# Skip term of a state-space layer by a diagonal matrix on TensorE, another order in front of its scan, and two norms in halves with roots on ScalarE

### Which function is being tuned?

```python
x = silu(conv(einsum('bld,ed->bel', ctx, in_proj_w)) + conv_b)     # u
dt_low, Bm, Cm = split(einsum('bdl,ed->bel', x, x_proj_w))
dt = softplus(einsum('brl,dr->bdl', dt_low, dt_proj_w) + dt_proj_b)
A = -exp(A_log)                                                    # 256 channels x 16 states
def step(state, inp):
    d, b, c, u = inp
    state = state * exp(d[..., None] * A) + (d * u)[..., None] * b[:, None, :]
    return (state, einsum('bdn,bn->bd', state, c))
y = scan(step)
y = y + D[None, :, None] * x                                       # the skip term
y = y * silu(z)                                                    # z = layernorm(x_in)
x = x_in + swapaxes(y, 1, 2)
x = x + moe0(layernorm(x))                                         # the norm behind the layer
...
h = x + attention(rmsnorm(x, norm1_w))
out = h + moe(rmsnorm(h, norm2_w))                                 # the norm ahead of the sparse layer
```

### Which lines change?

- The skip term D*x is no longer a VectorE pass (`with_skip`) but a matmul of u with a diagonal matrix of D (`skips`), which opens the accumulation in PSUM ahead of the first `add` of each channel half. The gate then reads the sum from PSUM, and for the first channel half stands one step earlier.
- In front, TensorE does `project(1)` ahead of key/value round 4, whose two halves go behind it and behind `step_size(1)`; ScalarE copies round 4 out behind the second logarithm. The logarithm takes 1 + e by its bias; `1 + e` of the second half is made by VectorE instead of GpSimd, and `remainder` waits for the logarithm.
- The additions to x at the layer's end move into the norm behind it, which now works in halves, with the root as ScalarE's exp(-ln(v)/2), followed by one refining step on VectorE (`norm_halves_act`). The norm ahead of the sparse layer is made the same way. Three loads of ScalarE's tables are written out. `norm` is dropped.

```diff
@@ -474,6 +516,7 @@
     bc_parts = ra.take(TOK, dt=BF16)
     sel = ra.take(NS, P, dt=BF16)
     A = ra.take(E2 * NS)
+    skips = ra.take(E2, P)
     hC = ra.take(2, TOK)
     c_row = ra.take(3, TOK)
     bc = ra.take(TOK, rows=2 * NS)
@@ -570,15 +613,16 @@
         pe.wait_ge(s["m_kv_copied"], 1)
         pe.wait_ge(s["m_u"], 1)
         project(0)
-        kv_round(4)
         pe.wait_ge(s["m_u"], 2)
         project(1).then_inc(s["m_dtlow_psum"], 1)
+        kv_round(4, range(0, 2))
         pe.wait_ge(s["m_kv_copied"], 4)
         pe.wait_ge(s["m_dtlow"], 1)
         step_size(0)
         pe.wait_ge(s["m_less"], 1)
         take_off(0)
         step_size(1)
+        kv_round(4, range(2, 4))
         take_off(1)
         for r in range(5, AHEAD):
             kv_round(r)
@@ -592,22 +636,29 @@
                 pe.matmul(g.bank(B_BANK + half), sel[0:96, k % NS, :], bc_parts[0:96, half * HALF:(half + 1) * HALF],
                           start=True, stop=True).then_inc(s["m_b"], 1)
 
+        def skip_over(j):
+            pe.wait_ge(s["m_made"], 4)
+            pe.wait_ge(*((s["m_hc"], 1), (s["m_gated"], 1))[j])
+            for half in range(2):
+                pe.matmul(g.bank(Y_BANK + half), skips[:, j, :], u[:, j, half * HALF:(half + 1) * HALF],
+                          start=True, stop=False, skip_group_check=True)
+
         def add(k):
+            if k % NS == 0:
+                skip_over(k // NS)
             for half in range(2):
                 if k == STEPS - 1 and half:
                     pe.wait_ge(s["m_products"], 2 * STEPS + 1)
                 else:
                     pe.wait_ge(s["m_hc"], k + 1 + (half if k == STEPS - 2 else k // (STEPS - 1)))
-                if k == NS:
-                    pe.wait_ge(s["m_gated"], 1)
                 pe.matmul(g.bank(Y_BANK + half), g.ident, hC[:, k % 2, half * HALF:(half + 1) * HALF],
-                          start=(k % NS == 0), stop=(k % NS == NS - 1), skip_group_check=True).then_inc(s["m_added"], 1)
+                          start=False, stop=(k % NS == NS - 1), skip_group_check=True).then_inc(s["m_added"], 1)
 
         def back(j):
-            pe.wait_ge(s["m_gated"], 2 + j)
+            pe.wait_ge(s["m_gated"], 1 + j)
             for i in range(NT):
                 if j and i == NT // 2:
-                    pe.wait_ge(s["m_gated"], 4)
+                    pe.wait_ge(s["m_gated"], 3)
                 b, r = i // 2, i % 2
                 ins = pe.transpose(g.ps[:, 4 * HALF + i * D + j * P:4 * HALF + i * D + (j + 1) * P],
                                    dtu[:, j, b * S + r * P:b * S + (r + 1) * P], g.ident)
@@ -651,7 +702,7 @@
 
         act.wait_ge(s["m_weights"], 48)
         act.activation(A, a_log, ACT.Exp).then_inc(s["m_aexp"], 1)
-        act.wait_ge(s["m_pad"], 2)
+        act.wait_ge(s["m_made"], 2)
         for b in range(4):
             j, n = b // 2, b % 2
             act.wait_ge(s["m_x1"], b + 1)
@@ -663,7 +714,6 @@
         act.wait_ge(s["m_conv"], 2)
         act.activation(th[:, 1, :], dt[:, 1, :], ACT.Tanh).then_inc(s["m_th"], 1)
         kv_out(3)
-        kv_out(4)
         act.preload_act_table_set(LN_EXP)
         split = lambda k: act.copy(bc_parts[2 * NS * k:2 * NS * (k + 1), :], g.ps[0:2 * NS, 4 * HALF:6 * HALF]).then_inc(s["m_bc_parts"], 1)
         act.wait_ge(s["m_dtlow_psum"], 1)
@@ -680,14 +730,13 @@
             act.activation(e[:, j, :], e[:, j, :], ACT.Exp, scale=-1.0).then_inc(s["m_e"], 1)
 
         def logarithm(j):
-            act.wait_ge(s["m_w"], j + 1)
-            act.activation(th[:, j, :], dtu[:, j, :], ACT.Ln).then_inc(s["m_ln"], 1)
+            act.wait_ge(s["m_e"], j + 1)
+            act.activation(th[:, j, :], e[:, j, :], ACT.Ln, bias=g.one).then_inc(s["m_ln"], 1)
 
         distance(0)
         shrink(0)
         act.wait_ge(s["m_bc_psum"], 1)
         split(1)
-        act.wait_ge(s["m_u"], 2)
         logarithm(0)
         act.wait_ge(s["m_bc_psum"], 2)
         split(2)
@@ -709,6 +758,7 @@
         shrink(1)
         decay(1)
         logarithm(1)
+        kv_out(4)
         kv_out(AHEAD - 1)
         for k in range(STEPS):
             if 1 < k + 1 < STEPS:
@@ -726,14 +776,16 @@
 
     def vector(dve):
         step = g.dve_steps
-        dve.memset(xpad[:, :, :, 0:TAPS - 1], 0.0).then_inc(s["m_pad"], 1)
+        dve.memset(xpad[:, :, :, 0:TAPS - 1], 0.0).then_inc(s["m_made"], 1)
         dve.wait_ge(s["ident"], 3)
         dve.tensor_scalar(less, g.identb[0:4 * NS, 0:4 * NS], -1.0, None, ALU.mult).then_inc(s["m_less"], 1)
         dve.wait_ge(s["m_sel"], 3)
         dve.tensor_copy(sel[0:96], ones[0:96, 0:NS].unsqueeze(2).to_broadcast([96, NS, P])).then_inc(s["m_sel"], 1)
-        dve.memset(by_seq(dA[1])[:, :, 0:1], 0.0).then_inc(s["m_pad"], 1)
+        dve.memset(by_seq(dA[1])[:, :, 0:1], 0.0).then_inc(s["m_made"], 1)
         dve.wait_ge(s["m_weights"], 48)
         step(dve.tensor_scalar(small[:, 0:10], small[:, 0:10], 0.5, None, ALU.mult))
+        for j in range(E2):
+            dve.tensor_scalar(skips[:, j, :], g.ident, skip[:, j:j + 1], None, ALU.mult).then_inc(s["m_made"], 1)
 
         def conv(j, k):
             v = dt[:, j, :].rearrange("p (b l) -> p b l", b=B)
@@ -785,6 +837,7 @@
 
         def remainder(j):
             dve.wait_ge(s["m_w"], j + 1)
+            dve.wait_ge(s["m_ln"], j + 1)
             return dve.scalar_tensor_tensor(e[:, j, :], dtu[:, j, :], -1.0, e[:, j, :], ALU.add, ALU.subtract)
 
         for i in range(EARLY_ROWS):
@@ -822,31 +875,25 @@
                 dve.tensor_tensor_scan(h[:, k % 2, of], dA[k % 2][:, of], g.bank(DBU_BANK + half), 0.0, ALU.mult, ALU.add)\
                    .then_inc(s["m_scanned"], 1)
 
-        def with_skip(j, half):
-            of = slice(half * HALF, (half + 1) * HALF)
+        def gate(j, half):
             dve.wait_ge(s["m_added"], 2 * NS * (j + 1) - 1 + half)
-            return dve.scalar_tensor_tensor(dtu[:, j, of], u[:, j, of], skip[:, j:j + 1], g.bank(Y_BANK + half), ALU.mult, ALU.add)
-
-        def gate(j, half):
-            y = by_seq(dtu[:, j, :])[:, 2 * half:2 * half + 2, :]
-            return dve.scalar_tensor_tensor(y, gates[:, 2 * half:2 * half + 2, j, :], 0.5, y, ALU.mult, ALU.mult)
+            y = g.bank(Y_BANK + half).rearrange("p (b l) -> p b l", b=2)
+            return dve.scalar_tensor_tensor(by_seq(dtu[:, j, :])[:, 2 * half:2 * half + 2, :], gates[:, 2 * half:2 * half + 2, j, :], 0.5, y,
+                                            ALU.mult, ALU.mult)
 
         for k in range(STEPS):
             inputs(k)
             if k == 1:
+                one_more(1)
                 remainder(1).then_inc(s["m_w"], 1)
             if k == NS + 1:
-                with_skip(0, 0)
-                with_skip(0, 1).then_inc(s["m_gated"], 1)
+                dve.wait_ge(s["m_gates"], 4)
+                gate(0, 0)
+                gate(0, 1).then_inc(s["m_gated"], 1)
             scan(k)
             if k == 1:
                 for i in range(EARLY_ROWS, NT):
                     normal(i)
-            if k == NS + 2:
-                dve.wait_ge(s["m_gates"], 4)
-                dve.wait_ge(s["m_gated"], 1)
-                gate(0, 0)
-                gate(0, 1).then_inc(s["m_gated"], 1)
         last = slice(HALF, TOK)
         dve.wait_ge(s["m_scanned"], 2 * STEPS)
         dve.wait_ge(s[f"m_c{(STEPS - 1) % 3}"], row_in(STEPS - 1))
@@ -855,13 +902,14 @@
            .then_inc(s["m_products"], 1)
         dve.wait_ge(s["m_gates"], 8)
         for half in range(2):
-            step(with_skip(1, half))
             gate(1, half).then_inc(s["m_gated"], 1)
         dve.wait_ge(s["m_k_squared"], 32)
-        for b in range(4):
-            dve.wait_ge(s["m_back"], b + 1)
-            xs = g.X[:, 2 * b:2 * b + 2, :].rearrange("p i d -> p (i d)")
-            dve.tensor_tensor(xs, xs, g.bank(4 + b), ALU.add).then_inc(s["layer_done"], 1)
+
+    def add_back(dve, b):
+        dve.wait_ge(s["m_back"], b + 1)
+        xs = g.X[:, 2 * b:2 * b + 2, :].rearrange("p i d -> p (i d)")
+        dve.tensor_tensor(xs, xs, g.bank(4 + b), ALU.add).then_inc(s["layer_done"], 1)
+        return s["layer_done"], base + b + 1
 
     def gpsimd(pool):
         for r in range(3):
@@ -901,8 +949,6 @@
                 pool.wait_ge(s["m_added"], 2 * (k - 1))
             pool.tensor_tensor(hC[:, k % 2, whole], h[:, k % 2, whole], c_row[:, k % 3, whole], ALU.mult).then_inc(s["m_hc"], 1)
 
-        pool.wait_ge(s["m_e"], 2)
-        pool.tensor_scalar(dtu[:, 1, :], e[:, 1, :], 1.0, None, ALU.add).then_inc(s["m_w"], 1)
         for k in range(STEPS):
             if k < STEPS - 2:
                 times_c(k, slice(0, TOK), 2 * k + 2)
@@ -917,6 +963,9 @@
             if 18 <= k < 22:
                 open_gate(4 + k - 18)
 
+    base = g.done_count
+    g.last_adds = [lambda dve, b=b: add_back(dve, b) for b in range(4)]
+    g.last_done = lambda dve, sem, count: None
     g.done_count += 4
     g.n_norm += 1
     g.n_own += NT
```

(81 more changed lines are left out.)

22 lines of the change are left out of this document (21 added, 1 removed).

### What does the profiler show before the change?

The page is one execution under the profiler, slowest core; times in us unless marked ns, Lnnn a source line. Parts: engine busy times, 40 slices in busy tenths (PEclk is TensorE's granted clock), DMA queues, the critical chain, the costliest instruction groups (busy, mean ns, idle before and its releaser), DMA issues.

```text
span 1442.0 us, 20925 instructions
## 1 busy us (share of the span) xinstructions
PE 1310.5 (91%) x6697; PEld 920.2 (64%) x6697; DVE 1019.6 (71%) x2264; ACT 706.4 (49%) x1825; POOL 272.7 (19%) x258
## 2 busy tenths in 40 slices
PE   7898699989996668999999789987999999989998
PEld 3455465663342355766776789976888888765555
DVE  6999877988986877778777522236666666667665
ACT  5797524444774847455554112225666666623110
POOL 0787310010000003222220371111111111201000
PEclk8899889999998879999999699998999999989999
DMA  6579600044502000010105488855222221101330
GB/s 224 169 252 318 206 2 0 0 74 76 89 10 85 0 0 1 1 37 1 37 1 146 168 314 309 305 191 191 74 73 73 74 78 66 36 1 48 82 92 29
DMA packets 83570, 141.80 MB, mean 98 GB/s; under 512 B 45606, under 2 KB 57327, under 8 KB 78528
## 3 DMA queue, kind: packets, MB, share of 16 engines
q1 hardware_dynamic: 80528, 134.44, 29.5%
q0 software_dynamic: 1872, 4.22, 0.8%
q10 hardware_dynamic: 1088, 2.10, 0.4%
HBM read 105.32 MB, written 26.37 MB: 91 GB/s over the span
## 4 chain that ended last, share of the span: by engine, by line
PE 74%; DVE 12%; ACT 5%; issue 3%; DMA 3%; POOL 2%; SPq 1%; DVEq 0%; POOLq 0%; ACTq 0%
PE psum L3363 5%; PE psum L2540 4%; PE psum L2106 4%; PE psum L2860 4%; PE psum L996 4%; PE psum L2912 4%; PE psum L2890 4%; PE psum L2148 4%; PE psum L2925 3%; PE psum L3373 3%; PE psum L603 2%; PE psum L537 2%; DVE roomB L1662 2%; PE psum L2138 2%; PE psum L2551 2%
## 5 line engine op out<-in xcount | busy, mean ns | idle before, releaser
L2982 ACT ACTIVATE roomA<-psum,roomA 128x256 f32<-128x256 f32 x128 | 70.9, 559 | 87.2 <-DVE roomA L3049 86.9
L2203 ACT ACTIVATE roomA<-psum,roomA 128x128 f32<-128x128 f32 (+1 forms) x128 | 53.2, 426 | 84.3 <-DVE roomA L2278 84.2
L1662 DVE TENSOR_REDUCE roomB<-psum 128x2 f32<-128x512 f32 x128 | 81.3, 685 | 10.5 <-PE psum L1501 10.0
L2711 DVE SCALAR_TENSOR_TENSOR roomA<-roomA,psum 128x512 f32<-128x512 f32 x23 | 15.9, 689 | 100.6 <-ACT roomA L2600 100.5
L2069 POOL TENSOR_TENSOR roomA<-roomA 128x512 f32<-128x512 f32 x40 | 51.1, 1279 | 176.6 <-DVE roomA L2271 176.6
L902 POOL TENSOR_TENSOR roomA<-roomA 128x1024 f32<-128x1024 f32 (+1 forms) x33 | 74.8, 2268 | 25.6 <-DVE roomA L822 24.9
L2106 PE MATMUL psum<-own,roomB 128*128 128x512 f32 x160 | 75.0, 594 | 3.4 <-DVE roomA L2270 2.1
L822 DVE TENSOR_TENSOR_SCAN roomA<-roomA,psum 128x512 f32<-128x512 f32 x64 | 74.3, 1200 | 0.9 <-ACT roomA L704 0.9
L3363 PE MATMUL psum<-roomA,roomB 128*112 128x512 f32 (+1 forms) x168 | 74.6, 593 | 0.0
L2912 PE MATMUL psum<-roomA 128*128 128x256 f32 x256 | 67.5, 386 | 1.7 <-ACT roomA L2990 0.7
L2890 PE MATMUL psum<-roomA 128*128 128x256 f32 x256 | 65.6, 379 | 1.7 <-ACT roomA L2982 1.7
(11 more groups left out here) (525 smaller groups left out, 3374.3 us busy)
## 6 DMA issues: line engine op xcount, KB each, us to landing
roomB<-m_w_dram SPq DMA_DIRECT2D x12, 1536.0 KB, 8.2
roomA<-m_w_dram SPq DMA_DIRECT2D x11, 1536.0 KB, 8.8
roomA<-m_c_rows SPq DMA_DIRECT2D x32, 512.0 KB, 4.6
a_kv_ready<-roomB SPq DMA_DIRECT2D x28, 512.0 KB, 5.3
roomA<-a_kv_ready SPq DMA_DIRECT2D x8, 1024.0 KB, 4.9
roomA<-a_kv_ready SPq DMA_DIRECT2D x16, 512.0 KB, 4.3
roomB<-a_w_dram SPq DMA_DIRECT2D x4, 1280.0 KB, 5.6
roomB<-f_w_dram SPq DMA_DIRECT2D x8, 624.0 KB, 4.3
```

The source lines that it names most:

```text
L1662: dve.tensor_reduce(maxneg[:, hp // 8, :, m, hp % 8], g.bank(m).rearrange("p (q k) -> p q k", k=S), AX.X, ALU.max, negate=True).then_inc(s ...
```

### How long did it take before?

| | |
|---|---|
| median of 3 runs | 1440.1 us (1439.5 to 1444.04) |
| the profiled execution | 1443.76 us, span 1442.0 us |
| mean granted TensorE clock in it | 0.95 |
| PE / DVE / ACT / POOL busy | 91% / 71% / 49% / 19% |
| L603 `add` in the steps, PE | x128, 62.1 us, mean 610 ns |
| L822 scan, DVE | x64, 74.3 us, mean 1200 ns |
| L813 product, DVE (45 to 200 us) | x61, 38.8 us, mean 680 ns |
| L537 `kv_round`, PE | x224, 59.5 us, mean 396 ns |
| L704 decay, ACT (45 to 200 us) | x30, 33.9 us, mean 1134 ns |

### What happened to the run time?

Slower: a run takes 0.64% more time than it did.

The changed kernel takes 1449.37 us in the median (6 runs, 1446.04 to 1452.85), the kernel before 1440.26 us (6 runs, 1439.5 to 1444.04): ratio 1.0064, 95% interval 1.0045 to 1.0083, so 0.64% slower. Its profiled execution took 1448.23 us (span 1446.5 us).

What follows compares the result with a forecast made beforehand. TensorE and ScalarE bound the front, nearly full VectorE and TensorE the scan loop. Terms 7.5 + 1.5 - 2 - 1.4 - 1.4 - 0.3 = +3.9 gave 1444.0 us, range 1437 to 1450 us.

Steps and rivals of the forecast that it cites:

- The main cause: In front of the scan loop: round 4's later copy delays round 5 and the first spread to near 47 us, +7.5 us.
- A late start passes through the steps: Inside the scan loop: VectorE and TensorE are both nearly full, so a late start passes through to the end.
- the forecast's way to the other side: Early loop steps absorb half the late start, gate passes give 4 us, kernel ends at 1435 us; chance of faster 0.18.
- The diagonal matmuls and the gates, +1.5 and -2: Scan loop: four added products, half at the thin start, +1.5 us; skip pass and 2.85 us gate against one pass, -2.
- The end of the layer, -1.4: Behind the scan loop: two passes of 0.75 us leave the path, -1.4 us.
- The norm in halves, -1.4: Norm behind the layer, 11.4 us from statistics to first matmul: halves with ScalarE's root give an estimated -1.4 us.
- The norm ahead of the sparse layer, 0.3 at most: Norm before the sparse layer: gives back 0.3 us at most, as ScalarE's second root now stands before its copies.

### Why was the prediction right on the cause and short on the size?

**The main cause, forecast: the copy of key/value round 4 on ScalarE now comes too late.** It was predicted that moving it behind two decays, an exponential and the second logarithm would hold the first spreading matmul back by 7.5 us, since round 5 uses the same PSUM banks and stands ahead of the spread. That is what happened, and it is the cause of the loss. In the changed kernel the copy ran at 41.70 us instead of 23.61, TensorE sat idle for 8.18 us before round 5, and the first spread started at 46.33 instead of 39.58 us: 6.75 us. With the copy alone moved ahead of the last correction, the first spread started at 37.25 and the first routing matmul behind the norm at 173.72 instead of 183.15 us, and the kernel took 1438.67 us where the kernel before took 1442.85 (ratio 0.9978). The copy itself came a little before the 43 to 44 us of the forecast, as the first spread did before its 47. With the new front order alone put into the kernel before, the ratio was 1.0059, against 1.0064 for the whole change.

**A late start passes through the steps: right.** In the kernel with the new front alone the lag was 7.91 us at the first spread and 7.64 us at the first routing matmul. So the forecast's way to the other side, early steps that take in half of the late start and an end at 1435 us, did not come. VectorE and TensorE have next to no idle time in the steps: over 84.2 us of them before the change (79.0 to 163.2 us) TensorE was busy for 80.5 and VectorE for 81.5.

**The diagonal matmuls and the gates, +1.5 and -2: right in sign, and near in sum.** The steps took 123.64 us before (39.58 to 163.22) and 122.52 after, so -1.1 where -0.5 was forecast. The products at the thin start cost more than the forecast had for them: 3.75 us for four records, at half the clock, and the first sum was complete 2.7 us later than with the old skip pass. But the steps behind took that in. In the middle of the steps VectorE's skip passes and gates fell from 5.04 to 1.47 us, more than the forecast's -2, but the chain of waits there then ran through TensorE, with 1.72 us of diagonal matmuls in it. With the old skip pass and gates put back into the changed kernel, the steps took 123.42 us and their end 1.4 us more, so the matrix saves 2.3 us in all; how that splits between the two terms is not shown.

**The end of the layer, -1.4: right.** From the first pass behind the last sum to the first addition to x there were 2.77 us before and 1.39 after. **The norm in halves, -1.4: a little less.** From the first addition to the first routing matmul there were 13.99 us before and 12.91 after, -1.1. **The norm ahead of the sparse layer, 0.3 at most: nothing.** From its statistics to the first gate matmul there were 8.02 us before (787.36 to 795.38) and 8.04 after (791.84 to 799.88). The first half's rows are ready sooner, but ScalarE's second root stands ahead of the two copies that the gate matmul waits for.

**What the forecast left out: the table load.** The sum of +3.9 us had no term for the loads of ScalarE's tables written into the change. The one at the start of the second layer's feed-forward part stood in the path, 1.28 us between the last copy of the attention and the first scaling. Where it was moved into idle time, the next instruction followed that copy at once, 1.30 us sooner. The stretch around it went from 91.4 back to 88.8 us, the length of before, but 1.6 of these 2.6 us stood ahead of the load, in code that the two kernels share, where the granted clock was 0.67 in one execution and 0.88 in the other. The Trainium skill, ScalarE: Activation LUTs, section "What ACT_TABLE_LOAD costs", gives about 1283 ns for a load, and this trace agrees (1283 ns); it also gives 1380 ns more for a drain at each switch. Here the next instruction began 1.30 us behind the load's start, so the measurement decides for the shorter figure.

**The size: forecast +3.9, measured +9.1 us.** The measured 1449.37 us lie 0.6 us inside the upper end of the range (1437 to 1450 us), so the range held with little to spare. The terms up to the routing matmul summed to +4.2 in the forecast (7.5 + 1.5 - 2 - 1.4 - 1.4) and to +3.17 in the trace, so they don't explain it. With the 1.3 us of the load that makes 4.5 us, and the profiled pair was 4.5 us apart. Two swings behind the routing matmul cancel out: 1.6 us won between 300 and 320 us, where the changed kernel had a granted clock of 1.00 over 10 us and the kernel before 0.83, and 1.5 us lost ahead of the load. The other 4.6 us of the difference of the medians lie in no profile: the profiled execution of before was 3.5 us above its median, that of the changed kernel 1.1 below.

What they are is not settled. Executions of one kernel differ by up to 9.3 us (1439.32 to 1448.61 for the kernel before), the kernel before had a median of 1440.26 us in six executions and of 1442.85 in fourteen others, and the ratio's interval of 1.0045 to 1.0083 stands for 6.5 to 12.0 us. The six executions of the changed kernel had mean granted clocks of 0.938 to 0.945, the two lowest (0.938 and 0.939) with the two longest times, 1452.85 and 1452.59 us; fourteen executions of the kernel before had 0.941 to 0.952. With the copy of round 4 moved ahead and the rest of the change kept, ten executions had 0.941 to 0.951, and little is left to explain: the trace gives -6.3 us at the routing matmul and +1.3 for the load, -5.0 in sum, and the medians differ by -4.2 us (interval -5.3 to -1.0). That speaks for scatter or a further cost of the late copy, rather than one of the matrix, the norms or the loads, but the interval is too wide to show it.

That a lower clock goes with the late copy is shown for the front, by the table of stretches between 40 and 80 us of the kernel before and of the changed one (stretch, length, busy us and counts of PE, PEld, DVE, ACT, POOL, then PEclk, DMA share, GB/s):

```profile
40.00:80.00 40.00, 34.31 (x106) 18.58 (x105) 37.20 (x41) 31.61 (x94) 31.83 (x17) 0.90 0.61 189
```

```profile
40.00:80.00 40.00, 33.56 (x94) 18.32 (x95) 30.91 (x35) 22.56 (x57) 22.29 (x12) 0.77 0.60 200
```

VectorE is busy for 37.20 of 40 us before and 30.91 after, which is the late start, and the granted clock falls from 0.90 to 0.77; with the copy moved ahead it was 0.91. The eight records of round 5 behind the 8.18 us of idle time took 3.78 us, 0.47 us each, where four such records take 0.86 us in the dense part, 0.22 each: the lower level (1.2 GHz) against the upper (2.4 GHz). But they took 3.78 us before the change too, with no idle time ahead of them, so this is no cost of the wait: the granted clock was 0.50 from 31 to 36 us in both kernels. The Trainium skill, TensorE: Matmul & The Clock Gate, section "Part 1: The HAM clock gate (the "warmup" mystery)", says that an idle engine falls to half its clock; round 5 does not show that fall, as the clock was at the lower level ahead of the idle time.

### What carries over to other kernels?

When a copy out of PSUM is moved later, look up which matmul reuses its banks, and what stands behind that matmul in TensorE's order: here one copy of 1.0 us, moved past seven activations, held 9 us of the path, while the gap in which ScalarE waited for TensorE would have taken it for nothing. In a stretch where two engines are full, a late start is handed on nearly whole, so judge a new order by the time of the first instruction of that stretch. A table load written by hand belongs into idle time of ScalarE, well ahead of its use; as the first instruction of a part it sits behind the last one of the part before, and adds its 1.3 us to the chain.

### What did the runs show that was not expected?

The 2.7 us by which the diagonal matmuls delay the first sum left no trace at the end of the steps, though TensorE is nearly full there. The late first spread did come through, 7.64 of 7.91 us of it. Where the steps made up for the late sum is not shown.

Moving a load of 1.28 us changed a stretch by 2.6 us in a pair of profiles, and half of that was not its doing: it stood ahead of the load, where the same code ran at a granted clock of 0.67 in one execution and 0.88 in the other. A stretch must be cut at the instruction that was moved before its whole length is put down to it.

The second of VectorE's old gates took 2.85 us in each of the three profiles that had it in the steps, in the kernel before (from 113.77 us) while GpSimd multiplied, whose product then took 2.72 us instead of 2.35. At the layer's end, with GpSimd idle, the same gate took 0.69 us. The new gates read the sum from PSUM, and took 0.69 us each in the steps too, next to a product of GpSimd at its usual 2.35 us.
